# Decoder block on one core: weight and context loads split into twelve groups, ramp and tail orders replaced

**Profile.** One profiled execution on the slowest core, in us unless ns is written; L12 is line 12 of the kernel. 1 busy time (PEld: TensorE's weight loads), 2 busy tenths in 40 slices (PEclk: granted clock), 3 DMA queues, 4 the chain that ended last, 5 costly groups with the idle time before them and its releaser, 6 DMA issues.

```text
span 1486.8 us, 32816 instructions
## 1 busy us (share of the span) xinstructions
...
## 2 busy tenths in 40 slices
PE   5989999999999999999999999999999999999876
...
DVE  4678888888888888888888888888888888888643
ACT  3467777777677777777777777777777777777651
...
PEclk9999999999999999999999999999999999999989
DMA  8330110001110000111100011110001111100000
...
DMA packets 112828, 44.61 MB, mean 30 GB/s; under 512 B 86161, under 2 KB 108817, under 8 KB 112657
## 3 DMA queue, kind: packets, MB, share of 16 engines
...
HBM read 26.22 MB, written 16.25 MB: 29 GB/s over the span
## 4 chain that ended last, share of the span: by engine, by line
PE 66%; DVE 19%; issue 5%; ACT 4%; SPq 3%; POOL 1%; DMA 1%; POOLq 0%; ACTq 0%; DVEq 0%
PE bank L425 56%; PE bank L431 4%; PE bank L693 3%; ACT x_prob L1416 3%; PE bank L793 2%; DVE x_o L1084 1%; DVE a_rC L959 1%; DVE x_stats L857 1%; DVE x L1091 1%; DVE f_stats L857 1%; DVE a_stats L857 1%; DVE x_nmax L1069 1%; DVE x_oT_lo L884 1%; DVE a_AT L962 1%; DVE x L1023 1%
## 5 line engine op out<-in xcount | busy, mean ns | idle before, releaser
L1416 ACT ACTIVATE x_prob<-bank,x_nmax 128x77 f32<-128x77 f32 x1024 | 318.7, 327 | 145.9 <-DVE x_nmax L1069 143.3
L1416 ACT ACTIVATION_READ_ACCUMULATOR x_prob<-bank,x_nmax 128x1 f32 x1024 | 210.3, 205 | 0.0
L1069 DVE TENSOR_REDUCE x_nmax<-bank 128x4 f32<-128x308 f32 x256 | 121.7, 475 | 97.9 <-PE bank L425 97.6
L1650 POOL TENSOR_TENSOR f_s<-f_s,f_wt 128x512 f32<-128x512 f32 x64 | 77.7, 1215 | 152.2 <-DVE f_wt L1154 114.7
L935 DVE SCALAR_TENSOR_TENSOR a_conv<-a_raw,cw,a_conv 128x256 f32<-128x256 f32 x384 | 165.6, 492 | 0.0
L1427 ACT ACTIVATE x_probT<-bank 128x256 f32<-128x256 f32 (+1 forms) x256 | 113.2, 442 | 31.6 <-PE bank L693 29.4
L693 PE MATMUL bank<-ident,x_prob 128*128 128x128 f32 x640 | 114.2, 276 | 3.3 <-ACT x_probT L1427 1.8
L959 DVE RECIPROCAL a_rC<-bank 128x256 f32<-128x256 f32 x64 | 111.6, 1746 | 1.2 <-PE bank L425 1.1
L425 PE MATMUL bank<-x_K_bd,x_Q_stack 128*128 128x308 f32 x256 | 93.0, 363 | 14.5 <-ACT x_prob L1416 8.8
L425 PE MATMUL bank<-x_probT,x_Vbd 128*64 128x256 f32 x768 | 97.0, 388 | 0.0
L1564 POOL TENSOR_SCALAR a_conv<-a_raw,cw 128x256 f32<-128x256 f32 x128 | 61.7, 496 | 57.6 <-ACT a_raw L1303 57.6
...
## 6 DMA issues: line engine op xcount, KB each, us to landing
...
x_Vbd<-v_tok SPq DMA_DIRECT2D x128, 9.6 KB
```

Of the source, the lines that this page charges most:

```text
L1069: dve.tensor_reduce(nmax[:, u % 2, :], X0[:, 0:UH * S2].rearrange("p (h s) -> p h s", h=UH), AX.X, ALU.min).then_inc(on.x_max, 1)
L1416: ins = act.activation(prob[:, col:col + S2], X0[:, i * S2:(i + 1) * S2], ACT.Exp, scale=-1.0, bias=nmax[:, u % 2, i:i + 1], accum_out=xsu ...
L1650: pool.tensor_tensor(fs[:, c, :].rearrange("p (e q) -> p e q", e=NE), fs[:, c, :].rearrange("p (e q) -> p e q", e=NE), spread(wt[:, c, :], ...
```

**Starting point.**

| | before |
|---|---|
| median of 3 runs | 1486.14 us (1485.04 to 1488.14) |
| the profiled execution's own time | 1488.57 us |
| its span in the profile | 1486.8 us |
| busy: TensorE / VectorE / ScalarE / GpSimd | 95% / 81% / 70% / 58% of the span |
| mean granted TensorE clock | 0.991 of full speed |
| chain that ended last: TensorE / VectorE / issue | 66% / 19% / 5% of the span |
| input and output traffic | 26.22 MB read, 16.25 MB written |

**Task.**

```python
def reference(x, ctx_1024, mask_Bx1xSxS2_bk0, ...):   # x (32,256,256), ctx (32,77,256), float32
    x = x + _L0_attn_ref(_layernorm(x), Wq, Wk, Wv, Ws, Wg, Wo, qconv_w, kconv_w, vconv_w, gnorm_w)
    x = x + _L0_xattn_ref(_layernorm(x), ctx_1024, ctx_1024, mask, W_q, W_k, W_v, W_proj, b_proj)
    x = x + _L0_ffn_ref(_layernorm(x), gate_w, Wu, Wv, Wo)
    return x

# attn: q, k, v = silu(short causal conv(h @ W)); rope on q and k; s = clip(h @ Ws, -32, 32)
#       o = gated recurrence over time on (q, k, v, s); o = rmsnorm(o) * gnorm_w * silu(h @ Wg); return o @ Wo
# xattn: softmax(Q K^T / 4 where mask else -1e10) V for 16 heads, then @ W_proj.T + b_proj
# ffn: logits = h @ gate_w; w, idx = softmax of top 2; sum over the chosen e of w_e * (silu(h @ Wu_e) * (h @ Wv_e)) @ Wo_e
```

**Patch.** The loads become steps of the SP stream. `weights` is cut into four groups, `other_weights` into three and the context keeps five, each with a semaphore of its own, and each user waits only for the group that it reads. The SP stream issues them between other steps. The orders of `first()` and `last()` on every engine are replaced; those of VectorE and GpSimd, and of `last()` on ScalarE, are left out below, as they are permutations of the same steps. The orders of `body` stay. Semaphores of VectorE steps that follow one another are merged (`stats` into `mv`, `f_topi` into `f_topf`, `f_gden`, `f_gw1` and `f_gw2` into `f_gw`), with the waits counted accordingly. No instruction of computation and no transfer is added or removed.

```diff
@@ -228,11 +228,11 @@
         G_BANK = X1, X2, F0, F1
 
 
-        ld_w = sem("ld_w")
-        ld_v = sem("ld_v")
+        ld_w = [sem(f"ld_w{i}") for i in range(4)]
+        ld_v = [sem(f"ld_v{i}") for i in range(3)]
         ld_x = [sem(f"ld_x{i}") for i in range(2)]
         ld_c = [sem(f"ld_c{i}") for i in range(2)]
-        ld_g = [sem(f"ld_g{i}") for i in range(2)]
+        ld_g = [sem(f"ld_g{i}") for i in range(NG)]
         kv_out = sem("kv_out")
         k_in = [sem(f"k_in{i}") for i in range(2)]
         vbd_in = [sem(f"vbd_in{i}") for i in range(2)]
...
@@ -282,27 +282,30 @@
             return ap.rearrange("(k p) n -> p k n", p=P)
 
         weights = [
-            (ident[:], a["ident"]),
-            (wqk_raw[:, :, 0, :], k_major(a["Wq"])), (wqk_raw[:, :, 1, :], k_major(a["Wk"])),
-            (wv_raw, k_major(a["Wv"])), (ws_raw, k_major(a["Ws"])), (wg_raw, k_major(a["Wg"])),
-            (cw[:, 0, :], a["qconv"].rearrange("c o k -> c (o k)")),
-            (cw[:, 1, :], a["kconv"].rearrange("c o k -> c (o k)")),
-            (cw[:, 2:4, :], a["vconv"].rearrange("(j p) o k -> p j (o k)", p=P)),
-            (tri_raw, a["tri"]), (cosT[:], a["cosT"]), (sinT[:], a["sinT"]),
+            [(ident[:], a["ident"]), (wqk_raw[:, :, 0, :], k_major(a["Wq"])), (wqk_raw[:, :, 1, :], k_major(a["Wk"]))],
+            [(wv_raw, k_major(a["Wv"]))],
+            [(ws_raw, k_major(a["Ws"])), (wg_raw, k_major(a["Wg"]))],
+            [(cw[:, 0, :], a["qconv"].rearrange("c o k -> c (o k)")),
+             (cw[:, 1, :], a["kconv"].rearrange("c o k -> c (o k)")),
+             (cw[:, 2:4, :], a["vconv"].rearrange("(j p) o k -> p j (o k)", p=P)),
+             (tri_raw, a["tri"]), (cosT[:], a["cosT"]), (sinT[:], a["sinT"])],
         ]
         other_weights = [
-            (headmask[:], a["headmask"]), (groupmask[:], a["groupmask"]),
-            (blockmask[:], a["blockmask"]), (iota8[:], a["iota8"]), (wo_raw, k_major(a["Wo"])),
-            (gnorm[0:VD, :], a["gnorm"].rearrange("(v o) -> v o", o=1)),
-            (gnorm[VD:2 * VD, :], a["gnorm"].rearrange("(v o) -> v o", o=1)),
-            (xwq_raw, k_major(a["xWqT"])), (xwp_raw, k_major(a["xWpT"])), (xbias[:], a["xbias"]), (fgate_raw[:], k_major(a["gate_w"])),
-        ] + [
-            (fwo_raw[i], a["fWo"].rearrange("e r n -> (e r) n").rearrange("(c p) n -> p c n", p=P)[:, 2 * i:2 * i + 2])
-            for i in range(2)
-        ] + [
-            (w[k].rearrange("p (e r) -> p e r", e=NE), a[n][:, k * P:(k + 1) * P, :].rearrange("e p r -> p e r"))
-            for w, n in ((fwu_raw, "fWu"), (fwv_raw, "fWv")) for k in range(KC)
+            [(headmask[:], a["headmask"]), (groupmask[:], a["groupmask"]),
+             (blockmask[:], a["blockmask"]), (iota8[:], a["iota8"]), (wo_raw, k_major(a["Wo"])),
+             (gnorm[0:VD, :], a["gnorm"].rearrange("(v o) -> v o", o=1)),
+             (gnorm[VD:2 * VD, :], a["gnorm"].rearrange("(v o) -> v o", o=1))],
+            [(xwq_raw, k_major(a["xWqT"])), (xwp_raw, k_major(a["xWpT"])), (xbias[:], a["xbias"]),
+             (fgate_raw[:], k_major(a["gate_w"]))],
+            [(fwo_raw[i], a["fWo"].rearrange("e r n -> (e r) n").rearrange("(c p) n -> p c n", p=P)[:, 2 * i:2 * i + 2])
+             for i in range(2)] + [
+                (w[k].rearrange("p (e r) -> p e r", e=NE), a[n][:, k * P:(k + 1) * P, :].rearrange("e p r -> p e r"))
+                for w, n in ((fwu_raw, "fWu"), (fwv_raw, "fWv")) for k in range(KC)],
         ]
+
+        def landed(group):
+            return 16 * len(group)
+
...
@@ -334,12 +335,26 @@
                 sp.dma_start(keep[r % 2][:], row_of(a["mask"], r).rearrange("o u (c p) s -> p (o u c) s", p=P)
                              ).then_inc(ld_c[r % 2], 16)
 
-            def g_load():
-                sp.dma_start(xwk[:], k_major(a["xWkT"])).then_inc(ld_g[0], 16)
-                sp.dma_start(xwv[:], k_major(a["xWvT"])).then_inc(ld_g[0], 16)
-                for g in range(NG):
-                    for k in range(KC):
-                        sp.dma_start(ctx_in[g][k], a["ctxT"][k * P:(k + 1) * P, g * GW:(g + 1) * GW]).then_inc(ld_g[min(g, 1)], 16)
+            def w_in(r, m):
+                if r > 0:
+                    return
+                for dst, src in weights[m]:
+                    sp.dma_start(dst, src).then_inc(ld_w[m], 16)
+
+            def v_in(r, m):
+                if r > 0:
+                    return
+                for dst, src in other_weights[m]:
+                    sp.dma_start(dst, src).then_inc(ld_v[m], 16)
+
+            def g_in(r, g):
+                if r > 0:
+                    return
+                if g == 0:
+                    sp.dma_start(xwk[:], k_major(a["xWkT"])).then_inc(ld_g[0], 16)
+                    sp.dma_start(xwv[:], k_major(a["xWvT"])).then_inc(ld_g[0], 16)
+                for k in range(KC):
+                    sp.dma_start(ctx_in[g][k], a["ctxT"][k * P:(k + 1) * P, g * GW:(g + 1) * GW]).then_inc(ld_g[g], 16)
 
             def g_store(r, m):
                 n = 4 * r + m
@@ -390,20 +405,13 @@
                 sp.dma_start(row_of(a["out"], r).rearrange("o (c p) d -> p (o c) d", p=P),
                              x2[r % 2][:]).then_inc(st_y[r % 2], 16)
 
-            def weights_in():
-                for dst, src in weights:
-                    sp.dma_start(dst, src).then_inc(ld_w, 16)
-                g_load()
-                for dst, src in other_weights:
-                    sp.dma_start(dst, src).then_inc(ld_v, 16)
-
             def first():
-                a_load(0)
-                weights_in()
-                x_load(0); a_load(1); g_store(0, 0); g_store(0, 1); x_vbd(0); g_store(0, 2); x_kin(0)
-                g_store(0, 3); g_store(1, 0); g_store(1, 1); x_load(1); x_load(2); g_store(1, 2)
-                g_store(1, 3); a_load(2); g_store(2, 0); g_store(2, 1); x_kin(1); x_kin(2); x_vbd(1)
-                a_load(3); x_vbd(2)
+                a_load(0); w_in(0, 0); g_in(0, 0); x_load(0); w_in(0, 1); a_load(1); w_in(0, 2)
+                w_in(0, 3); v_in(0, 0); v_in(0, 1); g_in(0, 1); g_store(0, 0); g_in(0, 2); g_store(0, 1)
+                v_in(0, 2); g_store(0, 2); x_kin(0); g_store(0, 3); g_in(0, 3); g_in(0, 4)
+                g_store(1, 0); x_load(1); g_store(1, 1); a_load(2); g_store(1, 2); x_load(2); x_kin(1)
+                g_store(1, 3); x_vbd(0); g_store(2, 0); g_store(2, 1); x_vbd(1); a_load(3); x_kin(2)
+                x_vbd(2)
 
             def body(i):
                 g_store(i, 0); x_load(i); g_store(i, 1)
...
@@ -451,7 +459,7 @@
 
             def a_turn(r):
                 if r == 0:
-                    pe.wait_ge(ld_w, W_LANDED)
+                    pe.wait_ge(ld_w[0], landed(weights[0]))
                 if r > 0:
                     pe.wait_ge(on.a_vtok, upto(r - 1))
                 pe.wait_ge(on.xn["a"], upto(r))
@@ -638,10 +646,8 @@
                         pe.wait_ge(on.g_hi, 2 * (g - 1) + i + 1)
                     else:
                         pe.wait_ge(on.g_v, 2 * (g - 1) + i - 1)
-                if n == 0:
-                    pe.wait_ge(ld_g[0], 16 * (2 + KC))
-                if g == 1 and i == 0:
-                    pe.wait_ge(ld_g[1], 16 * KC * (NG - 1))
+                if i == 0:
+                    pe.wait_ge(ld_g[g], 16 * (2 + KC if g == 0 else KC))
                 if i < 2:
                     ins = features(dst[:, :], lambda k: xwk[:, k, i * P:(i + 1) * P], lambda k: ctx_in[g][k])
                 else:
...
@@ -805,17 +811,16 @@
                     ).then_inc(on.f_y_ps, 1)
 
             def first():
-                a_turn(0); a_qk(0); g_mm(0, 0); a_v(0); g_mm(0, 1); g_mm(0, 2); a_s(0); g_mm(0, 3)
+                a_turn(0); g_mm(0, 0); g_mm(0, 1); a_qk(0); g_mm(0, 2); a_v(0); g_mm(0, 3); a_s(0)
                 a_g(0); g_mm(0, 4); g_mm(0, 5); g_mm(0, 6); a_c(0); g_mm(0, 7); g_mm(1, 0); a_ktok(0)
-                a_et(0); a_A(0); a_vtok(0); g_mm(1, 1); a_state(0); a_turn(1); a_ok(0); a_qk(1)
-                g_mm(1, 2); a_v(1); a_qt(0); a_P(0); a_s(1); a_o(0); g_mm(1, 3); a_g(1); g_mm(1, 4)
-                g_mm(1, 5); a_ot(0); g_mm(1, 6); a_wo(0); a_c(1); g_mm(1, 7); g_mm(2, 0); g_mm(2, 1)
-                x_turn(0); g_mm(2, 2); a_et(1); a_ktok(1); a_vtok(1); a_A(1); x_q(0); a_turn(2)
-                g_mm(2, 3); a_qk(2); x_s(0, 0); a_state(1); a_v(2); x_pt(0, 0); x_s(0, 1); a_ok(1)
-                x_s(0, 2); x_pt(0, 1); a_s(2); x_pt(0, 2); x_s(0, 3); a_qt(1); x_s(0, 4); x_pt(0, 3)
-                a_P(1); a_g(2); x_s(0, 5); a_o(1); x_s(0, 6); x_pt(0, 4); x_pt(0, 5); a_c(2); x_s(0, 7)
-                x_pt(0, 6); x_av(0, 0); x_pt(0, 7); a_ot(1); x_av(0, 1); x_rt(0); a_wo(1); a_et(2)
-                a_ktok(2)
+                a_et(0); a_A(0); a_vtok(0); a_state(0); a_turn(1); a_ok(0); a_qk(1); g_mm(1, 1); a_v(1)
+                a_qt(0); g_mm(1, 2); a_P(0); g_mm(1, 3); a_o(0); g_mm(1, 4); a_s(1); g_mm(1, 5); a_ot(0)
```

(118 more changed lines are left out.)

121 lines of the change are left out of this document (43 added, 78 removed).

**Outcome.** The kernel needs nearly the same time, 0.22% less.

| | before | after |
|---|---|---|
| median | 1486.47 us (12 runs) | 1482.45 us (12 runs, 1479.95 to 1487.82) |
| ratio, 95% interval | | 0.9978 [0.9968, 0.9988] |
| span of the profiled execution | 1486.8 us | 1480.2 us |
| mean granted TensorE clock in it | 0.991 | 0.992 |
| sample 0 stored, in the profile | 168.68 us | 160.72 us |

The kernel is 0.22% faster; the medians differ by 4.0 us where 6.5 were forecast. The two profiled spans differ by 6.6 us, more than the medians: the profiled execution before (1488.57 us) was 2.1 us slower than its median.

What follows compares the result with a forecast made beforehand. The prediction took the loop body as bound by TensorE and unchanged, so only start and end could move: 1486.1 - 5 (start) - 1.5 (end) = 1479.6 us, range 1473 to 1487.

Steps and rivals of the forecast that it cites:

- The start of the transposes: Start of kernel: first transposes no longer wait for the last weight load, begin near 7.4 us instead of 9.79; 2.4 us saved.
- The context products: Start of kernel: two context products placed behind the first transposes fill TensorE's wait for the transposed input; 1 us saved.
- The Wo gate and what follows to 130 us: VectorE no longer waits 3.47 us for a weight before scaling Wo; with the new order up to 130 us, 1.6 us saved.
- The ramp in sum: The first 130 us, ahead of the loop body: all gains at the start together, 5 us saved.
- The drain: Last 114 us: sample 31's final chain keeps its order; tighter packing before it saves 1.5 us of 29.3 us TensorE idle.
- The strongest way to the other side: Six weight loads behind the first value store stall ScalarE at fwu_hi; with poorer end order, 1490 us; chance of slower 0.12.

**Why the prediction was right in direction and half off in size.**

The prediction said 1479.6 us in a range of 1473 to 1487, a gain of 6.5 us; the kernel took 1482.45 us, a gain of 4.0 us by the medians and 3.3 us by the ratio 0.9978 [0.9968, 0.9988].

**The main cause: the loads.** With the new load groups, semaphores and queue order alone, and every compute engine's order as before, the kernel ran at 0.9959 [0.9945, 0.9974] of the time before, about 6 us less. That is all of the gain and more; the run does not separate the groups from the queue order. With the new ramp whole but the old drain it ran at 0.9967 [0.9955, 0.9978]; with the new drain alone at 1.0014 [1.0003, 1.0024]. The parts add up: -0.33% and +0.14% against -0.22% measured for the whole.

**The start of the transposes, counted as 2.4 us: right as a start.** The first transposes were to stop waiting for the last of twelve weight loads. They moved from 9.79 to 7.16 us, and with the new loads and the old orders the lead was 2.4 us in the first product that followed. What this alone is worth in the kernel's time no run isolates.

**The context products that were to fill TensorE's wait, counted as 1 us: not found.** With the new ramp orders sample 0 was stored at 160.8 us, with the old orders and the new loads at 160.1 us. With the new loads in both, the two context products ahead of it moved the first projection of sample 0 from 9.77 to about 13.7 us; TensorE was still at the lower clock then (0.41 us for a matmul that took 0.28 us later). By the first matmul on a_Er the old and the new orders were 0.3 us apart.

**The Wo gate and what follows to 130 us, counted as 1.6 us: too small.** VectorE waited for all 17 later weights before it scaled Wo. With the new loads and the old orders the matmul on a_Er, TensorE's next step of sample 0 behind VectorE's convolutions, came 7.3 us earlier than with the old loads. At the product with Wv, ahead of this gate, the lead was 3.3 us; the other 4.0 us appear between the two, where VectorE's waits for the weights and for sample 1 stood, and sample 0 was stored 6.2 us earlier. The rows that said so were in the trace before:

```profile
31.26 0.75 DVE L857 BATCH_NORM_STATS2 a_stats<-x 128x6 f32<-128x256 f32 x2 [1.55 <-DMA x<-in_x]
35.59 1.28 POOL L1569 TENSOR_TENSOR a_Er_lo<-a_E,a_Er_hi 128x512 fp32r<-128x512 f32 x1 [8.04 <-ACT a_Er_hi L1317]
37.01 0.55 PE L425 MATMUL bank<-a_Er_hi,tri 128*128 128x256 f32 x1 [3.82 <-POOL a_Er_lo L1569]
```

TensorE waited 3.82 us for a_Er_lo, behind a GpSimd wait of 8.04 us. The prediction read the head of that chain, VectorE's 3.47 us wait for a weight that it did not use, and did not follow it to TensorE. But the gate by itself is worth nothing: with a semaphore of its own for the scaling of Wo, and sample 1 loaded early, the matmul on a_Er came 4.5 us earlier and the kernel ran at 1.0013 [1.0002, 1.0024]. By the next waits, for stores and key rows issued late in the same queue, 0.4 us of that lead was left. That three or more waits in series were opened together is the reading that fits these runs; no run opened exactly those by hand, and four kernels that moved the twelve small value loads of sample 0 elsewhere in the queue put them in front of something needed and came out 0.5 to 0.7% slower.

The ramp in sum: forecast 5 us. In an execution whose ramp ran at full clock the old ramp stored sample 0 at 166.2 us, the changed kernel at 160.7, so 5.5 us; in time, the new ramp with the old drain gave 0.33%, 4.9 us. The 8.0 us between the first two profiles hold 2.5 us of clock. The total of the term was right, and that is in part luck: one part was too small and another was absent.

**The drain, counted as a gain of 1.5 us: the step that failed.** The prediction took the last stages of sample 31 as one chain that keeps its order and expected tighter packing ahead of it. That was argued from idle time (29.3 us of 114), not from a wait that the new order would shorten. Measured alone, the new drain costs 0.14%, 2.1 us, so this term is 3.6 us off, which covers the shortfall by the ratio (6.5 forecast, 3.3 measured). In the profiles the new drain took 112.1 and 112.7 us from the store of sample 28; the old one took 108.6 to 109.9 us in five, and 110.7, 111.5 and 113.5 in three in which the clock fell early in the drain. In the old order the product of sample 31 with Wo starts 32.1 us after that store, in the new one 36.5 us, as four more steps of other samples stand between it and TensorE's transposes ahead of it, which themselves start at 28.8 and 28.5 us. The transposes of sample 31 for the cross attention then wait 1.75 us for their input and start at 43.1 instead of 41.0 us. These 2.1 us are as much as the drain costs by the ratio, and half or more of the 2.2 to 4.1 us between the profiles; the rest comes later, where the clock differs too. That the product is moved back in the work of the very sample that ends last stands in the diff. That this step is the cause is read from the traces, not isolated: in the kernel with this product moved forward again it came 2.8 us earlier, but the projection of sample 30 came 2.6 us later, the transposes 2.8 us later, and the kernel ran at 1.0009 [0.9999, 1.0019] of the time before. So that run proves nothing about the cause.

**The strongest way to the other side: its stall did not happen, its poorer end order did.** The last weight loads, now behind the first value store, were to stall ScalarE at fwu_hi, its copy of a feed-forward weight, and with a poorer end order give 1490 us. The store itself was issued 7.5 us earlier, at 20.72 us, and fwu_hi ran at 38.46 us without idle time. The stall was priced from the old time of the store, although the change moved the store too. The poorer end order, named there in passing, is what the drain turned out to be.
